# A new table of slots and PSUM banks for a fused graph and state-space layer

**Trace summary.** One profiled execution on the slowest core, in us unless ns is written; L12 is line 12 of the kernel. 1 busy time (PEld: TensorE's weight loads), 2 busy tenths in 40 slices (PEclk: granted clock), 3 DMA queues, 4 the chain that ended last, 5 costly groups with the idle time before them and its releaser, 6 DMA issues.

```text
span 9854.0 us, 126409 instructions
## 1 busy us (share of the span) xinstructions
PE 7476.4 (76%) x26004; PEld 3817.5 (39%) x26004; DVE 8143.2 (83%) x13369; ACT 6231.1 (63%) x11880; POOL 6881.5 (70%) x4252
## 2 busy tenths in 40 slices
PE   7732587777777877787778777887788778877876
PEld 5611243433343333343333333333334333433333
DVE  8897688888888888888888888888888888888886
ACT  3500566666666666666666666666666666666665
POOL 5533577777777777777777777777777777777775
PEclk8755788888888888888888888888888888888888
DMA  7222444444454444444444454445444544444443
GB/s 274 60 25 25 116 133 139 140 138 135 135 140 136 137 135 139 138 137 132 140 138 138 130 142 137 137 130 143 136 139 131 141 138 139 131 139 139 139 135 89
DMA packets 674961, 1292.35 MB, mean 131 GB/s; under 512 B 97886, under 2 KB 112243, under 8 KB 674064
## 3 DMA queue, kind: packets, MB, share of 16 engines
q1 hardware_dynamic: 584296, 1086.78, 38.7%
q0 software_dynamic: 79968, 193.14, 7.5%
q10 hardware_dynamic: 9800, 2.99, 0.1%
HBM read 1057.38 MB, written 225.79 MB: 130 GB/s over the span
## 4 chain that ended last, share of the span: by engine, by line
PE 45%; DVE 19%; issue 14%; ACT 10%; DVEq 1%; ACTq 0%; POOL 0%; DMA 0%; SPq 0%; POOLq 0%
DVE HS L1552 8%; PE PSW L1478 7%; PE PSW L1505 7%; PE PSW L1511 7%; PE PSW L1447 5%; DVE GS L1562 3%; PE PSW L1454 3%; PE PSW L1457 3%; ACT PSA L1233 2%; PE PSY L1400 2%; PE PSW L1463 2%; PE PSW L1499 2%; PE PSW L1469 2%; PE PSW L1472 2%; DVE st_f L1536 1%
## 5 line engine op out<-in xcount | busy, mean ns | idle before, releaser
L1089 POOL TENSOR_TENSOR DB<-DXR,BB 128x1024 f32<-128x1024 f32 x1568 | 3681.3, 2363 | 1367.2 <-DMA DXR<-dx_rows 707.9
L1552 DVE TENSOR_TENSOR_SCAN HS<-PSA,last_h,DB 128x512 f32<-128x512 f32 x3136 | 3863.2, 1278 | 366.7 <-ACT PSA L1233 158.5
L1233 ACT ACTIVATE PSA<-DTR,a_rep 128x512 f32<-128x512 f32 x3136 | 2101.4, 691 | 1303.8 <-DVE HS L1552 1294.9
L1562 DVE TENSOR_TENSOR GS<-HS,CC 128x1024 f32<-128x1024 f32 x1568 | 1907.5, 1217 | 0.6
L1447 PE MATMUL PSW<-out_w,YV 128*128 128x256 f32 x1568 | 544.3, 508 | 472.7 <-DVE YV L1570 472.7
L1478 PE MATMUL PSW<-HAT,ff_w 128*128 128x512 f32 x1568 | 867.9, 706 | 15.6 <-ACT F L1376 8.4
L1400 PE MATMUL PSY<-GS,sel_y 128*32 128x512 f32 x6272 | 791.4, 613 | 57.2 <-issue 44.0
L1505 PE MATMUL PSW<-H0T,in_w 128*128 128x512 f32 x1568 | 725.5, 605 | 2.1 <-ACT XCP L1312 1.5
L1493 PE MATMUL PSW<-ff_w,F 128*128 128x256 f32 x3136 | 709.3, 379 | 0.0
L1511 PE MATMUL PSW<-XCP,conv_d 128*128 128x512 f32 x1568 | 689.3, 592 | 0.0
L1463 PE MATMUL PSW<-ident,LV 128*128 128x128 f32 x784 | 168.0, 353 | 654.4 <-ACT RS L1286 654.4
(11 more groups left out here) (220 smaller groups left out, 14225.8 us busy)
## 6 DMA issues: line engine op xcount, KB each, us to landing
DTR<-dt_rows SPq DMA_DIRECT2D x1568, 256.0 KB, 3.4
DXR<-dx_rows SPq DMA_DIRECT2D x1568, 256.0 KB, 3.9
agg_table<-zeros SPq DMA_DIRECT2D x98, 520.0 KB, 8.8
dt_rows<-DT SPq DMA_DIRECT2D x196, 256.0 KB, 2.0
dx_rows<-DTX SPq DMA_DIRECT2D x196, 256.0 KB, 2.3
BB<-bc_rows SPq DMA_DIRECT2D x196, 256.0 KB, 4.6
CC<-bc_rows SPq DMA_DIRECT2D x196, 256.0 KB, 5.5
X<-in_x,idx POOLq DMA_INDIRECT x392, 6.2
```

The source lines that it names most:

```text
L1089: c_pool.done(nc.gpsimd.tensor_tensor(DB[:, db_at(m1, s1), :, :], DXR[:, s1 % LDR, :].unsqueeze(1).broadcast_to([P, QN, CH]), BB[:, m1 % 2 ...
L1233: c_act.done(nc.scalar.activation(PSA[:, q, :], DTR[:, s1 % LDR, :], ACT.Exp, scale=a_rep[:, q, group(s1):group(s1) + 1]), f"a{q}_{s1}")
L1552: c_dve.done(nc.vector.tensor_tensor_scan(HS[:, q, :], PSA[:, q, :], DB[:, db_at(m, s), q, :], last_h[:, group(s), q:q + 1], ALU.mult, ALU ...
L1562: c_dve.done(nc.vector.tensor_tensor(GS[:, gs_at(m, s), :, :], HS[:, :, :], CC[:, m % 2, :, :], ALU.mult), f"g{s}")
```

**Starting point.**

- median of 3 runs (lowest to highest): 9862.44 us (9860.83 to 9872.49)
- profiled execution: its own time, its span: 9855.91 us, 9854.0 us
- busy, share of the span: TensorE: 7476.4 us, 76%
- VectorE: 8143.2 us, 83%
- ScalarE: 6231.1 us, 63%
- GpSimd: 6881.5 us, 70%
- chain that ended last: PE 45%, DVE 19%, issue 14%, ACT 10%

**Reference program.**

```python
h = relu(layernorm(x))
# local: graph attention over the edges -> agg; then
h_local = layer_norm(elu(agg + h + gat_b))
# global: mamba over the nodes sorted by degree
xc, z = split(h[perm] @ in_proj.T);  xc = silu(causal_conv4(xc) + conv_b)
dbc = xc @ x_proj.T
dt = softplus(dbc[:, :16] @ dt_proj.T + dt_b);  B, C = dbc[:, 16:32], dbc[:, 32:]
state[t] = exp(dt[t] * A) * state[t-1] + dt[t] * xc[t] * B[t]      # 256 channels x 16 states
y = ((state @ C) + xc * D_param) * silu(z) @ out_proj.T
h_attn = layer_norm(h + y[inv])
gate = sigmoid(h_local @ wl.T + h_attn @ wg.T)
h2 = gate * h_local + (1 - gate) * h_attn
out = x + layer_norm(h2 + relu(h2 @ ff1.T + b1) @ ff2.T + b2)
```

**Patch.** New numbers in all six tables. Apart from them: the tanh stage moves up in ScalarE's program, right behind silu, and where silu and tanh are due in one slot the code loads their function table once and the exp/ln table once behind both. Silu is at -9 before and after (slot 7). Tanh goes from 23 (slot 7) to 24 (slot 8). The gather of x, now at -24, waits for the statistics of the chunk before.

```diff
--- before.py
+++ after.py
@@ -899,15 +899,18 @@
 
 
 
-        AT_DVE = dict(st_p=-15, pick0=-6, pick1=-2, yv0=9, yv1=16, rden=11, elu=15, st_l=15, st_a=17, gm=24, st_f=30, hh=24)
-        AT_ACT = dict(ln_p=-15, ap_p=-15, h0T0=-13, h0T1=-13, xcp0=-12, xcp1=-12, z0=-11, z1=-11, silu=-9, rd=-8, sp0=-7, sq0=-7, sp1=-3, sq1=-3, exp=14, ln_l=16, ap_l=16, hLT0=18, hLT1=18, ln_a=18, ap_a=18, hAT0=20, hAT1=20, tanh=23, f0=25, f1=25, f2=26, f3=26, ln_f=30, ap_f=30)
-        AT_POOL = dict(gx=-19, dt0=-5, dt1=-1, ga=9, loc=11, diff=21, xb=22, fg=31, fo=33, out=34, dtx0=-5, dtx1=-1)
-        AT_SP = dict(rd=-6, bc=-3, st0=-4, st1=1)
-        AT_PE = dict(y0=4, y1=8, y2=13, y3=16, D0=2, D1=10)
-        USES = dict(h0T0=(-13, 1), h0T1=(-13, 2), in0=(-12, 0), in1=(-12, 1), in2=(-11, 1), in3=(-11, 2), cv0=(-10,
-                    1), cv1=(-9, 2), dbc=(-8, 2), dt0=(-7, 0), dt1=(-3, 1), hg0=(14, 1), hg1=(14, 2), hLT0=(18, 2),
-                    hLT1=(18, 0), out0=(16, 0), out1=(17, 1), hAT0=(20, 2), hAT1=(20, 0), gate0=(21, 0), gate1=(23,
-                    1), ff1_0=(25, 1), ff1_1=(25, 2), ff1_2=(26, 1), ff1_3=(26, 2), ff2_0=(28, 0), ff2_1=(29, 2))
+        AT_DVE = dict(st_p=-20, pick0=-6, pick1=-4, yv0=10, yv1=16, rden=3, elu=16, st_l=16, st_a=17, gm=25, st_f=29,
+                      hh=25)
+        AT_ACT = dict(ln_p=-17, ap_p=-16, h0T0=-14, h0T1=-14, xcp0=-12, xcp1=-12, z0=-11, z1=-11, silu=-9, rd=-8,
+                      sp0=-7, sq0=-7, sp1=-5, sq1=-4, exp=15, ln_l=16, ap_l=17, hLT0=18, hLT1=18, ln_a=17, ap_a=17,
+                      hAT0=19, hAT1=19, tanh=24, f0=25, f1=26, f2=26, f3=27, ln_f=29, ap_f=30)
+        AT_POOL = dict(gx=-24, dt0=-6, dt1=1, ga=-1, loc=6, diff=24, xb=22, fg=31, fo=31, out=35, dtx0=-6, dtx1=1)
+        AT_SP = dict(rd=-7, bc=-3, st0=-3, st1=4)
+        AT_PE = dict(y0=4, y1=9, y2=13, y3=16, D0=2, D1=12)
+        USES = dict(h0T0=(-14, 1), h0T1=(-14, 0), in0=(-13, 1), in1=(-12, 0), in2=(-11, 2), in3=(-11, 1), cv0=(-11,
+                    0), cv1=(-11, 1), dbc=(-9, 1), dt0=(-7, 2), dt1=(-6, 0), hg0=(13, 0), hg1=(14, 2), hLT0=(18, 2),
+                    hLT1=(18, 1), out0=(16, 1), out1=(16, 2), hAT0=(18, 0), hAT1=(18, 2), gate0=(21, 2), gate1=(21,
+                    0), ff1_0=(25, 1), ff1_1=(25, 0), ff1_2=(25, 1), ff1_3=(26, 2), ff2_0=(27, 1), ff2_1=(27, 2))
         uses = sorted(USES, key=lambda what: USES[what][0] % NG)
         home = {what: PSW[USES[what][1]] for what in USES}
 
@@ -1163,6 +1166,7 @@
                 at = AT_POOL["gx"]
                 if due(at, s, on):
                     cc, mm = c - at // NG, m - at // NG
+                    a_dve.wait(pool, cc - 1, "st_p")
                     a_pool.wait(pool, cc - 3, "xb")
                     alone(pool)
                     a_pool.done(nc.gpsimd.tensor_copy(idx[:, mm % 3, :].rearrange("p (s o) -> p s o", o=1),
@@ -1343,6 +1347,16 @@
                                                         bias=cols[:, CVB, h:h + 1]), f"silu{h}")
                     a_act.wait(act, cc, "in3")
                     a_act.done(nc.scalar.activation(XS[:, mm % 2, 2:4, :], XS[:, mm % 2, 2:4, :], ACT.Silu), "siluz")
+                at = AT_ACT["tanh"]
+                if due(at, s, on):
+                    cc = c - at // NG
+                    if not due(AT_ACT["silu"], s, on):
+                        nc.scalar.preload_act_table_set("silu_and_others")
+                    for h in range(HALVES):
+                        w = home[f"gate{h}"][:, :]
+                        a_pe.wait(act, cc, f"gate{h}")
+                        a_act.done(nc.scalar.activation(w, w, ACT.Tanh, scale=0.5), f"g{h}")
+                if due(AT_ACT["silu"], s, on) or due(AT_ACT["tanh"], s, on):
                     nc.scalar.preload_act_table_set("natural_log_exp_and_others")
                 at = AT_ACT["rd"]
                 if due(at, s, on):
@@ -1358,15 +1372,6 @@
                 at = AT_ACT["sq0"]
                 if due(at, s, on):
                     softplus_log(c - at // NG, 0)
-                at = AT_ACT["tanh"]
-                if due(at, s, on):
-                    cc = c - at // NG
-                    nc.scalar.preload_act_table_set("silu_and_others")
-                    for h in range(HALVES):
-                        w = home[f"gate{h}"][:, :]
-                        a_pe.wait(act, cc, f"gate{h}")
-                        a_act.done(nc.scalar.activation(w, w, ACT.Tanh, scale=0.5), f"g{h}")
-                    nc.scalar.preload_act_table_set("natural_log_exp_and_others")
                 for k in range(FF // P):
                     at = AT_ACT[f"f{k}"]
                     if due(at, s, on):
```

**Predicted.** Vector was taken to set the pace; about 9 of 13 us of waits per chunk go, 1.5 to 2 return, net 7 us times 98 chunks: 690 off 9862, 9180, shaded to 9210 us for TensorE queueing; range 9030 to 9600.

**Outcome.** Change in run time: -8.4%.

| | before | after |
|---|---|---|
| median (lowest to highest) | 9864.14 us (9860.83 to 9872.49) | 9034.55 us (9024.67 to 9039.28) |
| ratio, 95% interval | | 0.9157 (0.9141 to 0.9172) |
| profiled execution: span | 9854.0 us | 9030.9 us |
| busy: VectorE | 8143.2 us, 83% | 8145.9 us, 90% |
| busy: TensorE | 7476.4 us, 76% | 7206.2 us, 80% |

The account below looks back on a forecast made before the run.

Parts of the forecast that it names:

- VectorE sets the pace, and its waits carry the sum: Vector stands still about 13 us per chunk at a few fixed places; about 9 us of it can go.
- Tanh one slot later, and the products in front of it earlier: At the gate product's 5.1 us wait: tanh and consumer one slot later, transposes and gate products up to two slots earlier.
- The table loads stay four: On ScalarE, silu in slot 7 and tanh in slot 8 keep all four table loads of 1.28 us.
- New waits of 1.5 to 2 us per chunk at the scans: Part comes back at the scans, 1.5 to 2 us per chunk, from ScalarE's slots 7 to 9, third norm and dt bank.
- TensorE busy 86% of the stretch: TensorE would be busy 86% of the steady stretch after the change, with queueing behind it.
- the 30 us that had been added for queueing behind it: Queueing behind TensorE shaded the forecast from 9180 to 9210 us.
- The way to the other side: Gates wait for silu's bank, tanh a slot late, its loads block the scan: waits 15 us, 10,050 us; slower 0.10.

Follow-up runs that it names:

- three local moves: Old table with new stage code: first gate product behind the convolutions; tanh, gate product and mix one slot later; exponentials, ELU, statistics and scaling one slot later; 9801.31 us.

**Why the prediction was right, and where it missed.**

The kernel went from 9864.14 to 9034.55 us (ratio 0.9157, 0.9141 to 0.9172). The forecast was 9210 us with a range of 9030 to 9600, so the time lies at its fast end; 650 us were forecast and 830 came.

**The main cause.** The work of the engine that sets the pace is unchanged: VectorE is busy 8143.2 us before and 8145.9 us after. Its idle time fell from 1710.8 to 885.0 us, which is the whole gain; per chunk of 512 nodes it fell from 14.3 to 5.8 us. The waits for tanh (5.0 us per chunk), for the ELU's exponentials (2.9 us) and for the output product (1.1 us) are gone, and nothing of size took their place. No single move brings this. Undone one at a time in the kernel after, the place of tanh in ScalarE's program is worth 247 us, the earlier attention norm 218 us and the later end of the gate (tanh, gate product, mix) 142 us. In the table, "code" is the order of ScalarE's stages; in the new one tanh stands right behind silu, and the two share their table loads where they are due in one slot:

| kernel | median us | VectorE idle us per chunk | of it, scans for exponentials |
|---|---|---|---|
| before | 9864 | 14.3 | 1.7 |
| old table, new code | 9703 | 12.8 | 2.6 |
| old table and code, gate's end one slot later | 10202 | 17.1 | 6.4 |
| new code, gate's end and ELU later, gate products behind the convolutions | 9801 | 13.7 | 5.8 |
| the same, norm and gathers of x earlier | 9365 | 9.1 | 3.4 |
| the same, attention norm earlier as well | 9473 | 10.4 | 4.7 |
| new table, old code | 9282 | 8.4 | 1.7 |
| after, with the attention norm put back | 9253 | 8.4 | 4.1 |
| after, with the gate's end put back | 9176 | 7.5 | 0.6 |
| after | 9035 | 5.8 | 1.6 |

VectorE is busy 8143 to 8173 us in all ten kernels, so the time can only follow its idle time; what tells causes apart is which waits went and which came. (The per-chunk columns come from 1,000 us of each kernel and are good to some tenths of a us.) The three local moves on the old table with the new code took away the same three waits that the whole change takes away, and gained 0.6%; against the old table with the new code they lost 98 us.

**VectorE sets the pace, and its waits carry the sum: right.** The forecast named about 9 of 13 us per chunk that could go, in three places; 9 us went, in these places. The idle time itself was 14.3 us and not 13 (1000 - 838.74 us in 11.25 chunks); the smaller waits had been left out, which does not touch the sum.

**Tanh one slot later, and the products in front of it earlier: right as a pair.** The later slot alone, on the old table, cost 3.4%, since silu still waited 2.75 us for the convolution and the scan's exponentials then stood behind silu (3.9 us). In the new kernel it is worth 1.6%. With the gate's end put back there, VectorE waited 2.4 us per chunk in front of the gate product, against 5.0 us in the kernel before and 3.4 us in the old table with the new code. Those 2.4 us were put down to GpSimd's difference for the most part, but the second tanh, which waited up to 2.85 us for its gate product, ended about as late. So half of the wait for tanh goes by shared loads and earlier products, and the later slot takes the other half. The convolutions end 3.7 us instead of 7.9 us behind the start of slot 7's scans. The earlier attention norm and the gate products behind the convolutions both work towards this; how much each gives was not measured alone.

**The table loads stay four: right.** The change was described as a sharing of them. Its table puts silu into slot 7 and tanh into slot 8, so 48 loads of 1283 ns were seen in about 12 chunks. Sharing does pay where it happens: the new code on the old table, where both are in slot 7, has two loads per chunk and gained 1.7%. The Trainium skill, page "ScalarE: Activation LUTs", section "What ACT_TABLE_LOAD costs", gives about 1283 ns for a load and about 1380 ns of drain with it. The trace agrees on the first; of the second it shows nothing here, as the load begins 0.2 us or less behind the instruction before it and the next one starts as it ends.

**New waits of 1.5 to 2 us per chunk at the scans: the term that was mis-sized.** ScalarE was thought overfull in slots 7 to 9, and the attention norm, which now reads statistics made in its own slot, and the bank that the first dt product shares with a gate were expected to delay it. The scans' wait for exponentials went from 1.7 to 1.6 us per chunk; softplus added 0.5 us and the sums of y 0.1 us. So about 0.5 us came back, and the net is 8.5 instead of 7 us per chunk: some 140 us of the miss of 175 us.

**The stage code was not in the sum, and it is worth 247 us.** The forecast spoke of the loads alone. With the new table and tanh left behind the copy of RD, the kernel took 9281.5 us: ScalarE waited 2.4 us per chunk for the product in front of that copy with tanh behind it. Moving tanh up within its slot is some 30% of what the change brings, though it takes no load away. So the sum came near by two errors of opposite sign. The tables alone took the idle time from 14.3 to 8.4 us per chunk, 5.9 us where 7 were forecast (1.7 us of waits for tanh and 1.3 us for softplus were left), and the code took another 2.6 us that the forecast had at nothing. That the total fell inside the range is in part luck.

**TensorE busy 86% of the stretch: too high.** It was 83%. Its busy time fell from 70.5 to 67.3 us per chunk with the same instructions, so the 30 us that had been added for queueing behind it were not due.

**The way to the other side** (gates waiting for silu's bank, tanh a slot late) was not seen: the two gate products ran right behind the convolutions without a gap. A time beyond the 10,050 us named for it did come, with the gate's end moved one slot later and nothing else (10202 us), but by silu's wait for the convolution and the exponentials behind it, on the old table.

What stays open: how the difference of 330 us between the best partly moved old table (9365 us) and the kernel after divides among the order of products, the banks, the dt stages and the other GpSimd stages. These were not moved one by one.

**What to carry to other kernels.**

In a software pipeline with fixed slots, one wait of the pacing engine can cover several late producers. Taking it away by moving the consumer alone let them show here: +3.4%. And all three waits gone by local moves gave only -0.6%. A wait's releaser is the one that came last; look in the timeline at how close behind it the next one came, before you credit a move with the whole wait. Before you move a stage, list what each engine has in that slot in program order, and look at what stands behind it, above all the small work that feeds the pacing engine in the next slot. Within a slot, put what others wait for ahead of an instruction that itself waits; that alone was 2.7% here, and was easy to miss beside the new tables.

**What the runs showed of the hardware.**

TensorE's busy time changed with its gaps. Over the span it fell from 7476.4 to 7206.2 us for the same 26,004 matmuls, and the mean granted clock of the stretch rose from 0.88 to 0.92. The output product is where it shows best; before it TensorE stood 4.7 us per chunk for VectorE in the kernel before, and 0.5 us in the kernel after. Behind a gap of 5.06 us the first eight of these products took 3.78 us in the kernel before, and the next eight 1.89 us (granted clock 0.68 from 5067.92 to 5074.50 us). Behind a gap of 0.83 us the first eight took 1.99 us in the kernel after (granted clock 1.00 from 5009 to 5016 us). The kernel before, then the kernel after (busy us, mean ns | idle before):

```profile
L1447 PE MATMUL PSW<-out_w,YV 128*128 128x256 f32 x176 | 60.6, 504 | 52.6 <-DVE YV L1570 52.6
```

```profile
L1452 PE MATMUL PSW<-out_w,YV 128*128 128x256 f32 x208 | 50.3, 384 | 6.4 <-DVE YV L1575 6.4
```

In the run that moved the attention norm one slot earlier on the partly moved old table (9473 us), slow products behind gaps made matters worse. TensorE was busy 3.80 of 8 us with a granted clock of 0.55 (mostly the lower of its two levels, 1.2 GHz), and the sum over the states that came next took 3.64 us at 0.50, against 2.21 us at 0.85 in the run without that move (9365 us). Two stretches of that run (busy us by engine, then clock, DMA share, GB/s):

```profile
5069.00:5077.00 8.00, 3.80 (x16) 2.48 (x16) 7.29 (x12) 7.37 (x18) 6.15 (x7) 0.55 0.44 146
5077.00:5082.00 5.00, 4.40 (x17) 1.10 (x18) 4.55 (x6) 2.45 (x5) 3.68 (x2) 0.50 0.26 79
```

So products that were ready to start earlier ended later here: the first eight in products behind that sum ended 17.1 us behind the start of the transposes of LV (the local branch), against 15.2 us without the move, and the products that followed the gap ran at the lower clock.
